# One step less between normalising a tile and everything behind it in a software-pipelined projection

## What was changed

Every lag behind normalise is one smaller, on all engines: turn 5 to 4, copy_turn 6 to 5, project 7 to 6, and so on to copy_parts, 17 to 16. The lags of stats (0), normalise (4) and score (5) and the places of spread and power stay. The group's square root, gelu and reciprocal come one step earlier, at steps divisible by four. TensorE now turns in step s the tile that VectorE normalises in the same step s, and the loops are one step shorter (LAST_LAG 18 to 17). No work is added or removed.

```diff
--- before.py
+++ after.py
@@ -964,7 +964,7 @@
     G = GROUP
     RING = 2 * G
     NG, S_ = NT // G, NT * P // 2
-    LAST_LAG = 18
+    LAST_LAG = 17
     with ExitStack() as c:
         sem = lambda name: c.enter_context(nc.semaphore("p_" + name))
         sb = lambda n, s, dt=F32: c.enter_context(nc.sbuf_tensor("p_" + n, s, dt))
@@ -1088,7 +1088,7 @@
             pe.wait_ge(ident_set, 1)
             pe.wait_ge(brow_ready, 1)
             for step in range(NT + LAST_LAG):
-                for f, lag in ((turn_parts, 16), (light, 15), (turn_hidden, 13), (turn, 5), (project, 7)):
+                for f, lag in ((turn_parts, 15), (light, 14), (turn_hidden, 12), (turn, 4), (project, 6)):
                     if 0 <= step - lag < NT:
                         f(step - lag)
 
@@ -1141,10 +1141,10 @@
                 act.copy(gT[:, t % G, :], tpg[:, 0, :]).then_inc(g_copied, 1)
 
             for step in range(NT + LAST_LAG):
-                if step % G == 1 and 0 <= (step - 13) // G < NG:
-                    root((step - 13) // G)
-                    gelu((step - 13) // G)
-                for f, lag in ((copy_turn, 6), (square, 9), (copy_parts, 17), (copy_hidden, 14), (keep_v, 8), (high, 14)):
+                if step % G == 0 and 0 <= (step - 12) // G < NG:
+                    root((step - 12) // G)
+                    gelu((step - 12) // G)
+                for f, lag in ((copy_turn, 5), (square, 8), (copy_parts, 16), (copy_hidden, 13), (keep_v, 7), (high, 13)):
                     if 0 <= step - lag < NT:
                         f(step - lag)
 
@@ -1175,7 +1175,7 @@
             for step in range(NT + LAST_LAG):
                 if step % G == 0 and 0 <= step // G - 1 < NG:
                     power(step // G - 1)
-                for f, lag in ((weigh, 14), (bias, 11), (lowest, 15)):
+                for f, lag in ((weigh, 13), (bias, 10), (lowest, 14)):
                     if 0 <= step - lag < NT:
                         f(step - lag)
 
@@ -1272,18 +1272,18 @@
                 dve.tensor_tensor(T["x"][:, t, :], lb[:, 0:C], xb[:, t % RING, :], ALU.add).then_inc(x_added, 1)
 
             for step in range(NT + LAST_LAG):
-                for f, lag in ((bias, 8), (hidden, 8), (rest, 15), (mean_square, 9), (stats, 0)):
+                for f, lag in ((bias, 7), (hidden, 7), (rest, 14), (mean_square, 8), (stats, 0)):
                     if 0 <= step - lag < NT:
                         f(step - lag)
                 if step % G == G - 1 and step // G < NG:
                     spread(step // G)
-                for f, lag in ((normalise, 4), (score, 5), (add_light, 15)):
+                for f, lag in ((normalise, 4), (score, 5), (add_light, 14)):
                     if 0 <= step - lag < NT:
                         f(step - lag)
-                if step % G == 1 and 0 <= (step - 13) // G < NG:
-                    invert((step - 13) // G)
-                if 0 <= step - 13 < NT:
-                    norm(step - 13)
+                if step % G == 0 and 0 <= (step - 12) // G < NG:
+                    invert((step - 12) // G)
+                if 0 <= step - 12 < NT:
+                    norm(step - 12)
             dve.wait_ge(o.sem, o.n)
 
 
```

## The computation

```python
xn = _layernorm(x, axis=-1)
# attention: 16 heads of 16
qkv = xn @ W_qkv + b_qkv
q = _rmsnorm(q, qn_w); k = _rmsnorm(k, kn_w)        # over each head's 16 elements
# light feed-forward on the same xn
h = xn / max(norm(xn), 1e-12) * 16 * gamma_l
light_out = gelu(h @ w1_l.T + b1_l) @ w2_l.T + b2_l
s = xn @ routing_token                              # routing score
...
x = x + attention(q, k, v) @ W_proj + b_proj + light_out + heavy_out
```

## Where the time went without the edit

| | us |
|---|---|
| median of 3 executions | 2188.26 (2187.88 to 2188.33) |
| the profiled execution's own time | 2188.26 |
| its span | 2186.4 |
| busy PE / DVE / ACT / POOL | 2001.7 / 959.2 / 1397.6 / 326.7 |
| first to last projection of query and key (L1056) | 864.5 to 1028.7 |
| 890 to 1020 us: busy PE / DVE / ACT / POOL | 111.25 / 110.50 / 93.97 / 70.97 |

### Its profile

How to read it: one execution, slowest core, us unless ns; L and a number is a source line. 1 busy time by engine, 2 the same in 40 slices (tenths; PEclk the granted TensorE clock), 3 DMA queues, 4 the chain that set the end, 5 groups by cost and what they waited for, 6 DMA issues and landing times. The chain is left out here.

```text
span 2186.4 us, 32126 instructions
## 1 busy us (share of the span) xinstructions
PE 2001.7 (92%) x10143; PEld 855.5 (39%) x10143; DVE 959.2 (44%) x2355; ACT 1397.6 (64%) x1965; POOL 326.7 (15%) x358
## 2 busy tenths in 40 slices
PE   2797999999999996888599999999999999999998
PEld 1454556566565553454222222222222222222237
DVE  8557787877778784888203332132000000000003
ACT  2332323333323321577599999999999999999962
POOL 6110130331231232455200000001000000000000
PEclk9898999999999997999699999999999999999999
DMA  6200000000000000133300110111110011011004
GB/s 200 67 0 1 1 0 0 0 0 0 0 0 0 0 0 17 63 102 134 108 26 19 30 30 16 30 30 35 30 29 21 23 29 29 15 29 29 15 1 164
DMA packets 59205, 72.50 MB, mean 33 GB/s; under 512 B 12814, under 2 KB 50616, under 8 KB 59128
## 3 DMA queue, kind: packets, MB, share of 16 engines
q1 hardware_dynamic: 52728, 67.55, 10.1%
q10 hardware_dynamic: 5824, 2.38, 0.5%
q0 software_dynamic: 576, 1.57, 0.2%
HBM read 45.38 MB, written 26.08 MB: 33 GB/s over the span
## 5 line engine op out<-in xcount | busy, mean ns | idle before, releaser
L1544 ACT ACTIVATE s_e<-s_sc 128x1024 f32<-128x1024 f32 (+1 forms) x1056 | 980.4, 1002 | 53.1 <-PE s_sc L1575 45.5
L1575 PE MATMUL s_sc<-s_q,s_k 99*128 99x512 bf16 x2048 | 536.6, 383 | 20.3 <-DMA s_q<-softmax_shift 18.4
L1587 PE MATMUL s_ob<-s_e,s_v 128*32 128x512 f32 x4096 | 546.8, 606 | 0.1
L1575 PEld LDWEIGHTS s_sc<-s_q,s_k 99*128 99x128 bf16 x2048 | 158.5, 98 | 528.5 <-ACT s_e L1544 392.2
L1699 DVE COPY s_o<-s_ob 128x512 f32<-128x512 f32 x32 | 22.1, 692 | 671.7 <-PE s_ob L1587 671.7
L1587 PEld LDWEIGHTS s_ob<-s_e,s_v 128*32 128x32 f32 x4096 | 80.6, 108 | 218.4 <-ACT s_e L1544 131.1
L730 ACT ACTIVATE m_th<-m_mm,t_bg 128x512 f32<-128x512 f32 (+1 forms) x48 | 33.0, 687 | 143.9 <-PE m_mm L654 143.9
L720 ACT ACTIVATE m_tf<-m_mm 128x352 f32<-128x352 f32 x64 | 29.7, 464 | 129.3 <-PE m_mm L621 129.2
L645 PE MATMUL m_out<-t_wdq,m_hqT 128*128 128x256 f32 (+1 forms) x384 | 94.4, 387 | 1.1 <-ACT m_hqT L677 1.1
L660 PE MATMUL m_out<-t_wd,m_hT 128*128 128x256 f32 (+1 forms) x384 | 94.5, 388 | 0.0
L621 PE MATMUL m_mm<-t_wgq,m_xqT 128*128 128x352 f32 x256 | 90.6, 477 | 3.8 <-DVEq L846 3.8
(11 more groups left out here) (312 smaller groups left out, 2580.8 us busy)
## 6 DMA issues: line engine op xcount, KB each, us to landing
qk_parts<-p_partsT SPq DMA_DIRECT2D x48, 256.0 KB, 3.0
s_q<-qk_parts SPq DMA_DIRECT2D x192, 64.0 KB
s_k<-qk_parts SPq DMA_DIRECT2D x192, 64.0 KB
t_x<-in_L_attn_x SPq DMA_DIRECT2D x8, 512.0 KB, 3.7
xn_rows<-p_xn SPq DMA_DIRECT2D x8, 512.0 KB, 4.0
x_rows<-t_x SPq DMA_DIRECT2D x8, 512.0 KB, 2.9
t_v<-x_rows SPq DMA_DIRECT2D x8, 512.0 KB, 7.5
out<-t_v SPq DMA_DIRECT2D x16, 256.0 KB, 2.5
```

The source lines that it names most:

```text
L1544: act.activation(ex_of(s)[:, 0:n], sc[s % BANKS_][:, 0:n], ACT.Exp, scale=D ** -0.5).then_inc(S["exp_done"].sem, 1)
L1575: last = pe.matmul(sc[s % BANKS_][:, j * 512:(j + 1) * 512], ks[h][:, kt * P:(kt + 1) * P], qs[h][:, qc * 512:(qc + 1) * 512], start=True, ...
L1587: last = pe.matmul(ob[h][32 * qc:32 * qc + 32, :], vh[h][:, kt, :], ex_of(s)[:, j * 512:(j + 1) * 512], start=kt == 0, stop=kt == KT - 1)
```

## Forecast, written ahead of the run

The prediction took a TensorE-VectorE loop to bound the projection stage, on the path: +13 to +16 us over seven groups, against 2 to 4 us saved in filling, sum +11 us, so 2199 us, range 2188 to 2208 us.

## Timing with the edit

Slower: a run takes 0.98% more time than it did.

The changed kernel took 2208.66 us (median of 4, 2208.01 to 2212.04) against 2188.07 us before: slower by 20.6 us. The ratio is 1.0098, with a 95% interval of 1.0082 to 1.0113. The profiled execution took 2205.68 us; its span is 2203.9 us.

The account below looks back on a forecast made before the run.

Parts of the forecast that it names:

- The direction and the mechanism: Projection stage: TensorE's turn waits for its own step's normalise, closing a loop; chance 0.72 of slower by over 0.2%.
- The loop's length: Projection stage: 3.4 us turn to hidden plus 2.2 us to normalise's end, 5.6 us a step, 23.8 us a group.
- The cost in the full stretch: Projection stage: groups grow from 22.0 to 23.8 us, about 1.8 to 2.3 us each, seven groups, +13 to +16 us.
- the filling: Start of the pipeline, where steps are short: one step fewer, a gain of 2 to 4 us.
- the drain: End of the projection stage: keeps its lags against the projection, with no term in the sum.
- The group statistics in the loop: Between hidden correction and end of normalise on VectorE: 1.4 us more, once in a group of four.
- The opposite case: Slack in ScalarE steps absorbs the loop, removed step saves 4.5 us: 2184 us; chance 0.16 of faster by over 0.2%.

## Afterwards

### Why the prediction was wrong

**The direction and the mechanism were right.** The prediction said that the change makes TensorE turn (transpose) a tile in the very step in which VectorE normalises it. This closes a loop: TensorE's turn and projection, then VectorE's correction of the hidden columns and its normalise of the next tile, then the next turn. The main cause of the 20.6 us is this loop. Two runs show it from both sides. With normalise moved to the head of VectorE's step in the changed kernel, and nothing else, the kernel took 2180.1 us instead of 2208.7 us. With the old lags and only normalise and the routing score one step later, it took 2211.8 us, 24 us over the kernel before. What the shorter lags brought besides, the group's square root and gelu one step earlier and thinner margins, is no part of the loss.

The engines meet only where one waits for the other's semaphore. The Trainium skill puts it as "They run **in parallel** and synchronize only through semaphores" (Trainium Architecture — The Big Picture, Inside one NeuronCore). The trace agrees: in the changed kernel TensorE stood 43.5 us waiting for normalised tiles behind the first, and VectorE 53.3 us (33.4 + 19.9) waiting for projections, against none and 19.0 us before, with the same work on both.

**The loop's length was nearly right.** The forecast was 5.6 us for a plain step and 23.8 us for a group of four. Measured were 5.76 and 24.3 us. The difference is 0.06 us from the end of normalise to the turn, which was not counted, and 0.1 us more from the turn to the hidden correction.

**The cost in the full stretch was right.** The forecast was 1.8 to 2.3 us a group. From the turn of the 13th tile to that of the 29th, four groups, the kernel before took 90.1 us (910.82 to 1000.87) and the changed kernel 99.0 us (920.14 to 1019.14), 2.2 us more a group. Part of this agreement is luck, as both sides were longer than forecast. A group before averaged 22.5 us, not the 22.0 us of the one that was read, and one of the four after took 26.0 us, since one of its steps took 7.45 us, at a granted clock of 0.66 for 5 us (part of them at 1.2 GHz); without it the difference is 1.8 us. From the ninth to the last turn it was 126.6 us (887.72 to 1014.35) against 140.0 us (896.45 to 1036.42), 13.3 us more.

**The step that failed is the filling.** The forecast counted "one step fewer in filling the pipeline" as a gain of 2 to 4 us. It was a loss of 10.8 us: from the first turn to the ninth it took 36.9 us instead of 26.2 us. Two things were wrong in it.

- The loop was priced against the full step alone. In the filling the later stages are empty, and TensorE's step was 3.2 us, not 4.5 us. The loop hardly shrinks, to 5.1 us, because nearly all its members (turn, projection, hidden, mean_square, stats, normalise) are there from the first tiles on; only rest (VectorE's subtraction for the lower parts), 0.7 us, is not, and when it joins, at the eleventh tile, the step is 5.75 us. So a step cost 1.9 us more in the filling and 1.3 us more in a plain full step. In the full stretch part of that is given back: before, TensorE stood 3.1 us once a group for ScalarE, and in three of the four groups the next step took 5.2 to 6.0 us instead of 4.5 us (around the turn at 978.22 the granted clock was 0.56 from 978 to 981 us, mostly the lower level of 1.2 GHz; TensorE had stood 3.1 us for ScalarE up to 976.17). Over those four groups the granted clock was 0.94 to 0.98 before, and 1.00 in three of the four after (2.4 GHz throughout).
- Nothing was saved at the start. From the first normalise to the first bias it took 7.1 us before (861.01 to 868.11) and 7.0 us after (858.95 to 865.91). In steps in which an engine has nothing to do it passes on at once; the first tile moves at the pace of its data, and a lag in the list costs it nothing.

A second step was off: the forecast put the drain, the end in which the early functions have no tile left, at nothing. The removed step came back there: from the last normalise to the start of the last copy of the parts it took 49.0 us before (1010.4 to 1059.4) and 43.4 us after (1035.6 to 1079.0). Of these 5.6 us, 3.1 us lie ahead of the last turn and are in the figure above, and 2.5 us behind it. The sum read from the traces is 10.8 + 13.3 - 2.5 = 21.6 us for the stage, beside 20.6 us measured for the kernel. With the filling at 10.8 us in place of a gain of 3 us the forecast would have stood 13.8 us higher, at 2213 us. Two smaller terms bring that down: the drain's 2.5 us, and the full stretch, where the forecast put 14.5 us on seven groups (28 steps) and the 23 steps that lie between the ninth and the last turn cost 13.3 us. The time of 2208.66 us lay just above the range, which ended at 2208 us. The traces are one execution each, and over the whole kernel these two differ by 17.4 us: outside the stage the changed kernel's was 4.2 us shorter, though nothing differs there. So the sum isn't good to a microsecond.

How much of the loss the filling owns by itself depends on how it is asked. With normalise at the head for the first eight tiles alone the kernel took 2202.2 us, 6.5 us less than the changed kernel, not 10.8: it was 9.6 us ahead at the eighth turn and lost 3.4 us in its first two steps into the loop.

**The group statistics in the loop were priced right.** The forecast gave them 1.4 us in one step of four, and the trace shows 1.3 us (7.05 against 5.76 us). With them moved behind normalise the kernel took 2200.7 us, 8.0 us less, over seven such steps 1.1 us each. In the full stretch that step shrank from 7.05 us only to 6.35 us, since normalise itself took 0.88 us in it instead of 0.42 us.

**The opposite case did not come, but was not empty.** It said that slack absorbs the loop and 4.5 us are saved. Once the loop was cut by moving normalise to the head, the short lags did end 7.3 us under the kernel before (ratio 0.9968, 0.9957 to 0.9978). The same move of normalise with the old lags cost 6 to 7 us (ratio 1.0029, 1.0017 to 1.004), so the gain belongs to the pair; how it comes about wasn't isolated. In the traces 5.3 us of it lie in the stage: from the first turn to the last copy of the parts it took 197.8 us before and 192.5 us with the short lags and normalise at the head.

### What to carry to other kernels

In a pipeline of step lists, shortening a lag can close a loop between two engines: before shortening one, add up the round trip (consumer's work to producer's next turn at it) and compare it with the step, in the filling as well as in the full stretch, as the step is shortest where stages are empty. If a round trip is longer than the step, try the producer at the head of its list before lengthening all lags: here that one move was worth 28.6 us. It is no rule by itself: with the old lags, where there was no such loop, the same move cost 6 to 7 us. Steps at the start in which engines have nothing to do cost nothing here, so removing one saved nothing.

### What was unexpected of the hardware

In this stage, switching ScalarE's tables cost the loads and nothing beside them. The timeline of ACT in the kernel before:

```profile
949.42 1.28 ACT L1116 ACT_TABLE_LOAD   x1
950.72 0.40 ACT L1116 ACTIVATE p_rms<-p_ms,p_eps 128x128 f32<-128x128 f32 x1
951.13 1.28 ACT L1122 ACT_TABLE_LOAD   x1
952.43 0.63 ACT L1122 ACTIVATE p_gl<-p_zb 128x512 f32<-128x512 f32 x1
```

The two switches and the two activations took 3.64 us (949.42 to 953.06), 2.6 us of it loads. The Trainium skill (ScalarE: Activation LUTs, What ACT_TABLE_LOAD costs) gives about 1283 ns for the load, as here, and about 1380 ns for a drain beside it. No such drain shows here: the activation follows its load within 0.02 us.

The wait that the tables cause on TensorE also disappears from the table of waits once the loop is slower (21.8 us before, 2.6 us after), and comes back when the loop is cut (16.9 us with normalise at the head). A wait that vanishes from a profile needn't be a gain. The granted clock of TensorE was 0.95 between 890 and 1020 us before, with 111.3 us of matmuls in that stretch, and 0.99 after, with 98.7 us.
